# Rows of C read from a scratch in HBM, and batch 1's small steps ahead of the first scans

### What is the reference?

```python
def step(h, inp):
    dt, b_t, c_t, x_t = inp
    A_bar = jnp.exp(dt[:, :, None] * A)
    h = A_bar * h + (dt * x_t)[:, :, None] * b_t[:, None, :]
    y = jnp.einsum('ben,bn->be', h, c_t)
    return (h, y)
```

### What does the change do?

Batch b's 16 rows of C, which lie in 16 partitions, are stored once in a scratch in HBM (64 KB), and each broadcast reads its row from there. The four buffers and their waits stay. Batch 1's B is turned ahead of its delta projection and before the first drive, VectorE copies it out before its first scan, and ScalarE takes the delta projection out of PSUM in two halves, the second after the decay of step 2. The banks of PSUM are reordered to suit.

```diff
+        crows = nc.dram_tensor("scan_c_rows", (B, NS, L), F32, kind="Internal").ap()
...
-        Z_BANK = [(0, 1, 2, 3), (6, 7, 4, 5)]
+        Z_BANK = [(0, 1, 2, 3), (4, 5, 6, 7)]
...
         def s2_load(q, s):
-            for j in range(NJ):
+            def keep(b):
+                q.wait_ge(s2_drc, 2 * b + 2)
+                q.dma_start(crows[b], dtr[b][DT + NS:XB]).then_inc(s2_cc, 16)
+
+            def row(j):
                 b, n = j // NS, j % NS
-                q.wait_ge(s2_drc, 2 * b + 2)
+                q.wait_ge(s2_cc, 16 * (b + 1))
                 wait(q, s2_hc, EC * (j - 3))
-                q.dma_start(crow[j % 4].unsqueeze(1),
-                            dtr[b][DT + NS + n:DT + NS + n + 1, :].unsqueeze(1).to_broadcast([1, P, L])).then_inc(s2_cd[j % 4], 16)
+                q.dma_start(crow[j % 4], crows[b, n:n + 1, :].to_broadcast([P, L])).then_inc(s2_cd[j % 4], 16)
+
+            keep(0)
+            for j in range(4):
+                row(j)
+            keep(1)
+            for j in range(4, NJ):
+                row(j)
...
             def delta(b):
                 pe.wait_ge(s2_drc, 2 * b + 2)
                 if b:
-                    pe.wait_ge(s2_btc, 1)
+                    pe.wait_ge(s2_btc, 2)
...
             def turn_b(b):
                 if b:
-                    pe.wait_ge(s2_zc, 4)
+                    pe.wait_ge(s2_drc, 4)
+                    pe.wait_ge(s2_btc, 1)
...
                 if n == 0:
-                    pe.wait_ge(s2_zc, 4)
+                    pe.wait_ge(s2_zc, 2 * c + 2)
                     if b:
                         pe.wait_ge(s2_y2, c + 1)
-                    elif c:
-                        pe.wait_ge(s2_btc, 2)
...
             turn_x(0, 1)
+            turn_b(1)
             delta(1)
...
-                if k == 1:
-                    turn_b(1)
                 collect(k)
...
+            take_delta(0)
             for j in range(NJ):
                 if j + 1 < NJ:
                     decay(EC * (j + 1))
+                if j == 0:
+                    take_delta(1)
+                    act.wait_ge(s2_zc, 4)
```

More of the change, by code:

```diff
@@ L1464, in build @@
         s2_drc = sem("s2_drc")
+        s2_cc = sem("s2_cc")
         s2_cd = [sem("s2_cd%d" % i) for i in range(4)]
@@ L1823, in s2_act, with take_delta @@
             inputs_first(1)
[L1824 to L1829, removed]
+            def take_delta(c):
+                for i in range(2):
+                    n = 2 * c + i
+                    act.wait_ge(s2_z, 4 + n + 1)
+                    act.activation(dl[1][:, c, 512 * i:512 * i + 512], bank(Z_BANK[1][n]), ACT.Identity,
+                                   bias=db[:, c:c + 1]).then_inc(s2_zc, 1)
+            take_delta(0)
             for j in range(NJ):
@@ L1888, in s2_dve @@
                 dve.tensor_tensor(dx[:, c, :], x, xc[0][:, c, :], ALU.mult).then_inc(s2_mul, 1)
+            dve.wait_ge(s2_bt, 2)
+            dve.tensor_copy(bT[1].rearrange("p t n -> p (t n)"), bank(6)[:, 0:LB * NS]).then_inc(s2_btc, 1)
             def inputs_middle(j):
@@ L1921, in s2_dve @@
                                        ALU.mult, ALU.add).then_inc(s2_h, 1)
-                if k == 1:
-                    dve.wait_ge(s2_bt, 2)
-                    dve.tensor_copy(bT[1].rearrange("p t n -> p (t n)"), bank(6)[:, 0:LB * NS]).then_inc(s2_btc, 1)
                 if k % EC == EC - 1 and k // EC + 2 < NJ:
```

### Where does the old version spend its time?

How to read it: one execution, slowest core, us unless ns; L and a number is a source line. 1 busy time by engine, 2 the same in 40 slices (tenths; PEclk the granted TensorE clock), 3 DMA queues, 4 the chain that set the end, 5 groups by cost and what they waited for, 6 DMA issues and landing times.

```text
span 2381.3 us, 33167 instructions
## 1 busy us (share of the span) xinstructions
PE 1868.1 (78%) x12499; PEld 1224.3 (51%) x12499; DVE 1590.2 (67%) x2101; ACT 1195.2 (50%) x2056; POOL 949.6 (40%) x384
## 2 busy tenths in 40 slices
PE   6999999864435444458799998788898877799999
PEld 5444544642222222237677776555565554577776
DVE  4666664673223433348677777999999999976666
ACT  2355445355223333303445555676767766655554
POOL 2466655112332333321010000888888989910000
PEclk8899999977667777778899999999999999999999
DMA  3121120029998899930000000000000000010000
GB/s 80 23 55 28 28 54 2 11 8 27 29 32 35 37 35 35 36 51 1 30 28 27 27 14 1 1 2 2 1 2 2 28 1 2 15 41 14 27 14 18
DMA packets 39491, 53.85 MB, mean 23 GB/s; under 512 B 6147, under 2 KB 22758, under 8 KB 39334
## 3 DMA queue, kind: packets, MB, share of 16 engines
q1 hardware_dynamic: 38806, 50.69, 25.1%
q10 hardware_dynamic: 528, 1.05, 0.2%
HBM read 21.05 MB, written 1.05 MB: 9 GB/s over the span
## 4 chain that ended last, share of the span: by engine, by line
PE 41%; issue 27%; DVE 16%; POOL 5%; ACT 4%; another core or an unknown queue 3%; DMA 3%; SPq 1%; DVEq 0%; POOLq 0%; ACTq 0%; PEldq 0%
PE ps L46 8%; PE ps L47 7%; PE ps L48 7%; DVE negm L2691 6%; PE ps L532 3%; PE ps L548 2%; PE ps L581 2%; DVE AF L2698 2%; DMA AF<-AF 2%; PE ps L573 2%; POOL hc L1567 1%; POOL AR_plain L2496 1%; PE ps L2520 1%; PE ps L2603 1%
## 5 line engine op out<-in xcount | busy, mean ns | idle before, releaser
L1920 DVE TENSOR_TENSOR_SCAN AF<-AF,ps 128x1024 f32<-128x1024 f32 x64 | 146.1, 2285 | 340.5 <-PE ps L1664 339.1
L2691 DVE TENSOR_REDUCE negm<-ps 128x64 bf16<-128x1024 f32 x256 | 301.7, 1212 | 19.9 <-PE ps L2594 19.8
L2496 POOL TENSOR_TENSOR AR_plain<-AF 128x2048 f32<-128x2048 f32 x64 | 261.7, 4094 | 32.1 <-ACT AF L2647 31.9
L46 PE MATMUL ps<-XH,AR 128*128 128x512 f32 x616 | 254.6, 413 | 14.7 <-DVE XL L251 4.0
L2655 ACT ACTIVATE AF<-ps 128x1024 f32<-128x1024 f32 x192 | 196.3, 1022 | 132.5 <-PE ps L2603 131.1
L755 POOL TENSOR_TENSOR AF<-AF 128x2048 f32<-128x2048 f32 (+3 forms) x52 | 184.7, 3552 | 176.2 <-ACT AF L695 173.4
L47 PE MATMUL ps<-XL,AR 128*128 128x512 f32 x616 | 245.4, 398 | 0.0
L48 PE MATMUL ps<-XH,AR 128*128 128x512 f32 x616 | 245.1, 398 | 0.0
L1804 ACT ACTIVATE AR_plain<-AR_plain,AF 128x256 f32<-128x256 f32 x192 | 80.1, 495 | 299.8 <-PE ps L1664 299.7
L695 ACT ACTIVATE AF<-ps 128x512 f32<-128x512 f32 (+1 forms) x304 | 154.0, 576 | 143.8 <-PE ps L532 68.3
L2603 PE MATMUL ps<-negm,ident_bf 128*128 128x512 bf16 x512 | 161.3, 398 | 80.7 <-DVE negm L2691 80.2
(11 more groups left out here) (329 smaller groups left out, 4465.7 us busy)
## 6 DMA issues: line engine op xcount, KB each, us to landing
AR<-AR SPq DMA_DIRECT2D x96, 128.0 KB, 2.4
AF<-AF SPq DMA_DIRECT2D x16, 512.0 KB, 64.2
AF<-AR_plain SPq DMA_DIRECT2D x16, 512.0 KB, 54.1
AF<-in_L_ffn_Wg_dram SPq DMA_DIRECT2D x21, 256.0 KB, 2.8
AF<-in_L_ffn_Wu_dram SPq DMA_DIRECT2D x21, 256.0 KB, 3.1
AF<-in_L_ffn_Wd_dram SPq DMA_DIRECT2D x21, 256.0 KB, 3.9
AF<-in_L_attn_a_Wq_dram SPq DMA_DIRECT2D x1, 512.0 KB, 4.1
AF<-in_L_attn_a_Wout_dram SPq DMA_DIRECT2D x1, 512.0 KB, 9.2
```

The source lines that it names most:

```text
L46: pe.matmul(out, ah, bh, start=start, stop=False)
L2496: pool.tensor_tensor(p6[m % 3].rearrange("p (j q i) -> p j q i", j=HJ, i=2), e6[m % 4].rearrange("p (j q i) -> p j q i", j=HJ, i=2), w6i[: ...
L2691: dve.tensor_reduce(negm6[:, j % 4, :], bank(2 * (j % 3), 2).rearrange("p (j q i) -> p q j i", j=HJ, i=2), mybir.AxisListType.XY, ALU.max, ...
```

### What were the times without the change?

| | |
|---|---|
| median of 3 runs | 2395.92 us (2391.93 to 2398.88) |
| profiled execution | 2383.14 us, span 2381.3 us |
| scans of this stage, first to last start | 540.5 to 1041.5 us |
| busy, whole span | PE 78%, VectorE 67%, ScalarE 50%, GpSimd 40% |
| DMA busy share, 580 to 700 us | 0.94, at 30 GB/s |
| granted TensorE clock, 580 to 700 us | 0.67 (whole span 0.902) |

### Did it help?

Faster: a run takes 13.2% less time than it did.

The changed kernel takes 2079.77 us (median of 4 runs, 2078.18 to 2081.13) against 2394.37 us of the kernel before (4 runs, one more than in the table of its time). The ratio is 0.8684, with a 95% interval of 0.8669 to 0.8699: 314.6 us, or 13.2%, are gone.

A forecast was written before the change was run, and what follows sets the result against it. Copying the rows of C was taken to bound the scans; 64 steps at 2.60 us (166 us) plus about 25 us give 191 instead of 503 us, so 2396 us becomes 2084, stated as 2086 us, range 2058 to 2150 us.

The forecast's parts named there:

- the copying of rows bounded the scans: Scans stretch over 501.0 us, 7.95 us apart though one lasts 2.29 us; copying the rows of C bounds them.
- One row every 14 to 16 us: Broadcasts before the change: median 64.2 or 54.1 us to land, up to four in flight; about two steps' time.
- a row from HBM lands in 4.1 us or faster: Rows of C after the change: a 512 KB HBM load landed in 4.1 us, under two steps' 5.2 us.
- the strongest rival: All 16 DMA engines reading the same 4 KB of HBM serialize: 18 us a row, about 2469 us; chance of slower 0.02.
- The pace of 2.60 us a step: Scan loop after the change: engines set the pace, scan 2.29 us, TensorE's collect 1.89 us with drive; 64 steps are 166 us.
- The allowance of 25 us for everything else: Added to the 166 us of steps: low-clock start, batch 1's softplus pieces, turning its inputs, gates and small waits.
- The start at the low clock: Start of the scan stretch: an item of the about 25 us allowance, given no size of its own.
- The softplus pieces, the turning of inputs and the gates: Batch 1's softplus on ScalarE and GpSimd, turning its inputs, and the gates: items of the 25 us, not sized singly.
- small waits among four nearly full engines: Scan stretch after the change: last item of the about 25 us allowance, given no size of its own.
- The clock stayed high: Scan stretch after the change: with the work unbroken the clock should stay high; no size given.
- one or two us either way: Batch 1's moved small steps: worth one or two us, faster or slower.
- its own sum of 2084 us: Whole kernel: 2396 us less 312 us saved, the stage taking 191 us in place of 503 us.

### Why was the prediction right?

The forecast was 2086 us, 2058 to 2150 us; measured were 2079.8 us.

**Main cause.** In the kernel before, each row of C was copied to 128 partitions by reading one partition of SBUF 128 times, and this reading set the pace of the scans. With only the source of the rows changed to a scratch in HBM the kernel took 2082.3 us instead of 2393.4 us, 311 of the whole change's 314.6 us. With the source put on 128 partitions of SBUF (other values in place of C, one run), no HBM involved, it took 2088.7 us. So what helped is not HBM as such but that a row's reads no longer all fall on one partition or its neighbours (two adjacent source partitions gave nothing, two that are 16 apart halved the time of a row).

**That the copying of rows bounded the scans: right.** GpSimd's idle time of 309 us ahead of its products with the rows of C, which the profile put down to "issue", is gone with the slow copies, and waits of 31 us for the scan itself are left.

**"One row every 14 to 16 us": right as a mean, coarse in its mechanism.** It was read as landing time over four in flight and as the scans' spacing. The timeline of the kernel before shows 19.4 us between rows that lie in neighbouring partitions, 512 KB / 19.4 us = 27.0 GB/s, and shorter steps in between (15.4 and 6.8 us), so that four rows took 61.3 us instead of 77.6. Adding a second source partition next door left the 19.4 us (the kernel took 2456.0 us), adding one 16 partitions away made it 9.7 us (2179.3 us). So the limit belongs to a group of neighbouring partitions, not to a partition; how large the group is no run varied. The prediction had neither this group nor a reason for the rate; it needed only the mean. The 60 us that the adjacent pair lost stay unexplained.

**That a row from HBM lands in 4.1 us or faster: right.** Its median was 3.6 us, below the 5.2 us that two steps need (the longest, 6.8 us, held nothing up: GpSimd never waited for a DMA), so the strongest rival, 128 reads of the same 4 KB of HBM holding each other up at 18 us a row, did not come about.

**The pace of 2.60 us a step, with the scan and TensorE as its bound: right.** TensorE sets it: it was busy for all of the 40 us from 700 to 740 us, VectorE for 34.2 us. The scans run 2.60 us apart wherever nothing else comes in, and 63 intervals of it make 164 us of the 185.1 us.

**The allowance of 25 us for everything else: close in size, in part by luck.** The other 21 us are the counterpart, but no item of the 25 us had been worked out. The start at the low clock, one of its items, did not come (granted clock 1.00 from 540 to 580 us). The softplus pieces, the turning of inputs and the gates did cost: for instance 7.5 us from one scan to the next at 581 us, where GpSimd did a softplus addition first and TensorE, left idle for 3.5 us, went on at the low clock (0.57 from 581 to 588 us, four matmuls in 3.78 us), 5.9 and 4.8 us at the two turnings of batch 1's inputs, and twice 5.4 us around batch 0's gates.

```profile
583.34 3.78 PE L1690 MATMUL ps<-AF,ident 128*128 128x512 f32 x4 [3.53 <-POOL AF L1580]
```

Some 3 us more came from a wait that its "small waits among four nearly full engines" did not name: twice a small VectorE multiplication took about 2 us instead of 0.33 while GpSimd ran a product, and the next scan came 4.2 and 4.0 us after the last. The clock stayed high as forecast, 0.98 over the stretch against 0.71.

**The moved small steps, "one or two us either way": the sign was left open, the size about right.** Alone they gave nothing (ratio 1.0005, 0.9996 to 1.0015). On top of the fast rows the traces show the scans' stretch 4.7 us shorter (189.8 to 185.1 us), of which 2.1 us are given back ahead of the first scan (35.9 us from the layer norm's last VectorE work to it instead of 33.9), since batch 1's B is turned and copied there. That leaves 2.6 us, as the medians differ (2079.8 against 2082.3 us), though their intervals overlap. The forecast of 2086 us itself is 2 us above its own sum of 2084 us, without a reason given.

### What carries over to other kernels?

A broadcast to all partitions out of one SBUF partition is paid on the reading side: here 19.4 us for 512 KB where two steps of work need 5.2 us, so it bounds the stage. Store such rows once in HBM (64 KB landed in 1.9 us here) and read them from there. A source spread over two partitions 16 apart helps too, but less (9.7 us a row, 2179 us for the kernel). Four buffers in flight did not hide the limit, since rows from neighbouring partitions share it (19.4 us apart); more buffers, or an order of the states that puts rows from far partitions in flight together, were not tried. Where the profile calls a long regular wait "issue", compare the DMA's time to landing with its size, and the spacing of the waits with what one transfer would need.

### What did the runs show of the hardware that was not expected?

- The queue's own issue of such a transfer took up to 17.6 us in the kernel before and 0.32 us where the rows landed in 3.6 us. What comes behind slow rows on the queue is held up too: the load of the weight `W_fc` right behind the last rows, at 994.41 us, stood in its issue for 16.83 us.
- The source limit is shared by neighbours (19.4 us a row with one source partition or two adjacent ones, 9.7 us with two that are 16 apart): rows from adjacent partitions, in flight together, still came 19.4 us apart in most steps.
- A small multiplication of VectorE (128x256, both sides in SBUF) grew from 0.33 to 2.07 us when it began while GpSimd ran a product (a second one, at 608.56 us, to 1.87 us). Its line in the changed kernel, and the case from the timeline:

```profile
L1916 DVE TENSOR_SCALAR AR_plain<-AR_plain,AF x32: 321/328/2067, 543.0 to 724.6; 128x256 f32<-128x256 f32 x32
```

```profile
601.41 2.00 POOL L1580 TENSOR_TENSOR hc<-AF 128x1024 f32<-128x1024 f32 x1
601.49 2.07 DVE L1916 TENSOR_SCALAR AR_plain<-AR_plain,AF 128x256 f32<-128x256 f32 x1
```

  It ended at 603.56 us, just after GpSimd's product at 603.41 us. In the kernel before, with GpSimd mostly idle, its longest was 0.80 us. Why it grew these traces do not show. The scans, which read one input from PSUM, kept their 2.29 us beside GpSimd's products.
